# Expert results fetched in the experts' stage, four loads of both results a token, weighted and added by two engines, stored in four pieces

## Chip, cores and metric

One core of one Trainium2 chip runs the whole network as one program. The metric is the device time of one execution in microseconds (us). A core has TensorE (matmuls; PE in the profile, its weight loads PEld), VectorE (DVE), ScalarE (ACT), GpSimd (POOL) and SyncE (SP), each with an instruction queue of its own, and DMA engines that move data between DRAM and the on-chip memory (SBUF). Engines wait for each other by semaphores.

## The reference

Four layers of a vision model on 4 x 256 = 1024 tokens of 192 float32 features. Three of its blocks send each token to experts: `moe1` (8 experts, the two best for each token), `switch` (16 experts, the best one, with a limit of 64 tokens an expert and image) and `moe3` (as `moe1`, other functions). Around them stand attention blocks and layer norms.

```python
h = h + _L1_ffn_ref(_layernorm(h, axis=-1), ...)   # moe1: two experts a token, gelu
h = h + _L2_attn_ref(_layernorm(h, axis=-1), ...)
h = h + _L2_ffn_ref(_layernorm(h, axis=-1), ...)   # switch: one expert a token, relu
h = h + _L3_attn_ref(_layernorm(h, axis=-1), ...)
h = h + _L3_ffn_ref(_layernorm(h, axis=-1), ...)   # moe3: two experts a token, silu
return h
# inside moe1 and moe3: out[token] = weight1 * expert_a(x[token]) + weight2 * expert_b(x[token])
```

What a block of experts adds to a token is a weighted sum of one or two rows of 192 numbers.

## The kernel before

Tokens lie on the 128 partitions, in 8 tiles (`t`) of 128 tokens; the residual `c.H` is [128, 8, 192] in SBUF. A pair of tiles is called q or n, 0 to 3.

The program is a row of stages. `stage` opens a `Block`, in which each engine runs its own part, and at the block's end all engines meet at a barrier (line 110 in the profile): each runs a DRAIN and signals, GpSimd gathers the signals after its own DRAIN and releases all. Then GpSimd clears the semaphores of the stage before (line 109) beside the work of the next one.

A block of experts runs as three stages. In the first (`route_top2`, or `switch_route`) the router chooses experts, the normalised tokens are written to DRAM (`token_rows`, by `write_rows`; for two experts a token two copies, one after the other, tokens 0 to 1023 and again 0 to 1023), and each pair of token and expert gets a place; `pair_ids` holds the row number of each pair. In the second (`experts_in_blocks`) 23 blocks of 128 places are worked through: GpSimd gathers their rows (line 1748), TensorE, ScalarE and VectorE do the expert's two matmuls, and GpSimd scatters the results to DRAM (`returned_rows`, line 2079). There SyncE only loads each block's second weights (line 2090), and its queue is empty from the last of them on. After the last block VectorE has, in switch alone, the `meanwhile` part: an addition over all of `c.H` and eight `scalar_tensor_tensor` (lines 2421 and 2423).

In the third stage `Returned.load` (line 2022) makes SyncE wait until all scatters have landed and then load the results, for each pair of tiles one load a result; each pair has a semaphore, `back0` to `back3`. After moe1 and switch that stage is `norm_and_turn`: VectorE adds a pair's results to `c.H` (`add_tile`, lines 2223 and 2427: one `scalar_tensor_tensor` a tile and result, which multiplies by the token's weight and adds, each held until the one before is done), takes its statistics (lines 221 to 224), ScalarE the square root (line 230, `deviation`), and then VectorE normalises the pair before (line 239); TensorE transposes the result. ScalarE begins that stage by loading the square root's table (line 192, `load_table`, with a tiny activation). After moe3 the third stage is `hand_out`, with no norm: VectorE adds, and SyncE stores `c.H` to the output in two halves (line 2982).

The first weights of the experts lie in `c.wres` (`experts_w` in the profile), 16 places wide; moe1 and moe3 use the first 8.

Of the kernel before, what the change touches and what calls it, by code (L numbers as in the profile page):

```python
# [24 lines left out]
P = 128  # L25
# [4 lines left out]
D = 192  # L30
# [173 lines left out]
class Norm:  # L204
# [60 lines left out]
    def scalar_part(self, act, jobs):  # L265

        load_table(self.c, ACT.Sqrt)
        for q in range(3):
            self.deviation(act, q)
        mine = [key for key in jobs.by("s") if key[0] == "norm"]  # L270
        for key in mine:
            if key[1] == 0:
                self.take(act, jobs, key)
        self.deviation(act, 3)
        for key in mine:
            if key[1] > 0:
                self.take(act, jobs, key)
# [15 lines left out]
def norm_and_turn(c, X, XN, XT, width, eps, gain=None, shift=None, returned=None):  # L293

    nc = c.nc
    with ExitStack() as mem:
        with stage(nc, JOB_SEMS + NORM_SEMS) as (block, s):
            jobs = Jobs(c, s, Norm.turns(width))
            norm = Norm(c, mem, s, X, XN, XT, width, eps, gain, shift)
            if returned:  # L300
                block.sync(returned.load)

            @block.vector
            def _(dve):
                step = Steps(dve, s["vector_step"])
                for q in range(4):
                    if returned:
                        for t in (2 * q, 2 * q + 1):
                            returned.add_tile(dve, step, t)
# [6 lines left out]
            def _(act):  # L316
                norm.scalar_part(act, jobs)
# [361 lines left out]
def constants(c, block, s):  # L679
# [4 lines left out]
    def _(pool):  # L684
# [3 lines left out]
        nc.gpsimd.iota(c.pair_ids[:, :], pattern=[[P, 2 * NT]], base=RETURNS, channel_multiplier=1,  # L688
# [1067 lines left out]
def write_rows(c, eng, k, rows):  # L1756

    eng.dma_start(c.token_rows[k * T:(k + 1) * T, :].rearrange("(t p) d -> p t d", p=P), rows[:, :, :]).then_inc(
# [250 lines left out]
class Returned:  # L2009


    def __init__(self, c, outs, K, add):
        self.c, self.outs, self.K, self.add = c, outs, K, add

    def load(self, sp):

        c = self.c
        sp.wait_ge(c.soft["returned"], c.soft_at["returned"])
        rows = c.returns[RETURNS:RETURNS + 2 * T, :].rearrange("(k t p) d -> p t k d", p=P, k=2)
        for n in range(4):  # L2020
            for k in range(self.K):
                sp.dma_start(self.outs[:, 2 * n:2 * n + 2, k, :], rows[:, 2 * n:2 * n + 2, k, :]).then_inc(  # L2022
                    c.soft[f"back{n}"], 16)

    def add_tile(self, dve, step, t):

        dve.wait_ge(self.c.soft[f"back{t // 2}"], self.c.soft_at[f"back{t // 2}"])  # L2027
        self.add(step, t)
# [16 lines left out]
def experts_in_blocks(c, name, route, K, E, func, b1=False, affine=None, meanwhile=None, load_next=(), b2=None):  # L2045
# [9 lines left out]
    with ExitStack() as mem:  # L2055
# [9 lines left out]
        for n in range(4):  # L2065
            c.soft_at[f"back{n}"] += 16 * K
        wres_done = c.wres_at
        expert_of = lambda b: block_expert.rearrange("p (b one) -> p b one", one=1)[0:1, b, :]
        with stage(nc, "turned rows_turned w1_copied hidden_ready hidden_taken outputs_ready outputs_taken vector_step "
# [15 lines left out]
            def _(sp):  # L2085
                for b in range(BLOCKS):
# [3 lines left out]
                    sp.dma_start(r2[b % RING2][:, :, :], w2[e]).then_inc(s[f"w2_in{b % RING2}"], 16)  # L2090

# [118 lines left out]
def top2_ffn(c, name, router, func, eps, then, b1=False, affine=None, load_experts_in_route=None, load_next=(), b2=None):  # L2210

    nc = c.nc
    with ExitStack() as mem:
        gate = [mem.enter_context(nc.sbuf_tensor(f"{name}_gate{k}", [P, NT], F32)) for k in range(2)]
        with ExitStack() as rows:
            route = Route(c, name, rows)
            route_top2(c, router, gate, route, eps, load_experts_in_route)
            experts_in_blocks(c, name, route, 2, 8, func, b1, affine, load_next=load_next, b2=b2)
        outs = mem.enter_context(nc.sbuf_tensor(name + "_outs", [P, NT, 2, D], F32))

        def add(step, t):
            for k in range(2):
                step.then(nc.vector.scalar_tensor_tensor(c.H[:, t, :], outs[:, t, k, :], gate[k][:, t:t + 1], c.H[:, t, :],  # L2223
                                                         ALU.mult, ALU.add))

        then(Returned(c, outs, 2, add))
# [177 lines left out]
def switch_ffn(c, then):  # L2404
# [5 lines left out]
    with ExitStack() as mem:  # L2410
# [14 lines left out]
        def add(step, t):  # L2425

            step.then(nc.vector.scalar_tensor_tensor(c.H[:, t, :], outs[:, t, 0, :], keep[:, t:t + 1], c.H[:, t, :],
                                                     ALU.mult, ALU.add))

        experts_in_blocks(c, "switch", route, 1, SE, ACT.Relu, meanwhile=meanwhile)  # L2430
        then(Returned(c, outs, 1, add))
# [533 lines left out]
def hand_out(c, returned, out, out_done):  # L2965

    with stage(c.nc, "vector_step added") as (block, s):
        @block.vector
        def _(dve):
            step = Steps(dve, s["vector_step"])  # L2970
            for g in range(2):
# [188 lines left out]
```

## Time and profile before

| what | us |
|---|---|
| median of 3 runs | 1263.88 (1263.51 to 1264.08) |
| the profiled execution, whole | 1266.35 |
| its span, first to last instruction | 1264.60 |
| TensorE busy | 1034.8 (82%) |
| VectorE busy | 523.3 (41%) |
| ScalarE busy | 370.3 (29%) |
| GpSimd busy | 286.4 (23%) |

The profile is one execution; its times are counted from the first instruction. Busy shares are means over stages that differ: TensorE is near full inside the expert stages and mostly idle between them. Such a gap is read from the timeline of its own stretch, which gives for each group of instructions its start, its length, how many there were, and in brackets how long its engine was idle before and what ended that.

### The profile page before, as it was taken

The page shows a single profiled execution, that of the slowest core. Times are in us where ns is not written, and L with a number is a line of the kernel's source. Part 1 is how long each engine was busy: PE and PEld are TensorE (multiplying, and loading weights), DVE is VectorE, ACT ScalarE, POOL GpSimd, SP SyncE. Part 2 cuts the span into 40 slices and gives each one's busy share as a digit, 9 for nine tenths or more (in the row PEclk, how much of TensorE's full clock was granted, in tenths as well). Part 3 has the DMA queues.
Part 4 walks back from the last instruction along what each step waited for, and adds up shares of the span by engine and source line. Part 5 has one row for each costly group of instructions (what it writes and reads, how often), then busy time and mean ns, then how long its engine had stood idle before and what let it go on. Part 6 is the DMA issues. An engine that isn't in the chain of part 4 may idle for free. (4 is left out here: it accounts for less than half of the span.)

```text
span 1264.6 us, 21987 instructions
## 1 busy us (share of the span) xinstructions
PE 1034.8 (82%) x8683; PEld 814.6 (64%) x8683; DVE 523.3 (41%) x1276; ACT 370.3 (29%) x854; POOL 286.4 (23%) x324
## 2 busy tenths in 40 slices
PE   7788888798998999846998489649994899639993
PEld 7566475554657889736997254539992455529993
DVE  0483774454145367541221561532225154541222
ACT  0434534223333422213433221212221244403320
POOL 1100695311002000223542000034422000133431
PEclk9888988799997799857999599659996989659997
DMA  9500000000000000095752591035542500134552
GB/s 367 160 1 1 0 1 1 3 1 1 1 0 2 3 3 4 2 227 163 237 170 83 118 203 29 25 101 172 162 136 70 112 1 1 49 101 126 173 158 95
DMA packets 44357, 103.17 MB, mean 82 GB/s; under 512 B 6624, under 2 KB 25120, under 8 KB 44128
## 3 DMA queue, kind: packets, MB, share of 16 engines
q1 hardware_dynamic: 31408, 77.59, 21.5%
q0 software_dynamic: 7248, 16.03, 4.8%
q10 hardware_dynamic: 5600, 8.15, 2.3%
q8 instruction: 70, 1.15, 0.4%
q14 instruction: 31, 0.25, 0.1%
HBM read 90.25 MB, written 11.50 MB: 80 GB/s over the span
## 5 line engine op out<-in xcount | busy, mean ns | idle before, releaser
L2132 PE MATMUL psum<-moe_w,moe_hidden 128*128 128x192 f32 x552 | 99.4, 331 | 0.0
L248 PE MATMUL psum<-ident,normed 128*96 128x128 f32 (+1 forms) x168 | 34.9, 337 | 78.1 <-DVE normed L239 64.6
L2132 PEld LDWEIGHTS psum<-moe_w,moe_hidden 128*128 128x128 f32 x552 | 88.6, 190 | 2.9
L248 PEld LDWEIGHTS psum<-ident,normed 128*96 128x96 f32 (+1 forms) x168 | 20.8, 154 | 90.5 <-DVE normed L239 49.4
L2079 POOL DMA_INDIRECT returned_rows<-moe_rows,moe_goes_to x46 | 46.7, 1015 | 133.0 <-DVE moe_rows L2204 69.0
L2117 PE MATMUL psum<-moe_rowsT,moe_w 128*128 128x128 f32 x552 | 71.4, 280 | 0.0
L2117 PEld LDWEIGHTS psum<-moe_rowsT,moe_w 128*128 128x128 f32 x552 | 69.6, 197 | 0.3
L2175 ACT ACTIVATE moe_hidden<-psum,moe_w 128x128 f32<-128x128 f32 x138 | 38.1, 375 | 59.8 <-PE psum L2122 59.8
L1748 POOL DMA_INDIRECT moe_rows<-token_rows,moe_source x46 | 45.7, 993 | 32.4 <-issue 25.0
L2132 PE MATMUL psum<-switch_w,switch_hidden 128*128 128x192 f32 x276 | 49.7, 331 | 0.0
L2189 DVE COPY moe_w<-experts_w 128x1158 f32 (+1 forms) x46 | 35.0, 762 | 27.4 <-issue 16.8
L230 ACT ACTIVATE rstd<-mv,eps 128x2 f32<-128x2 f32 x56 | 16.2, 294 | 102.6 <-DVE mv L224 102.6
L2132 PEld LDWEIGHTS psum<-switch_w,switch_hidden 128*128 128x128 f32 x276 | 44.3, 190 | 1.5
L2122 PE MATMUL psum<-moe_rowsT,moe_w 64*128 64x128 f32 x552 | 43.4, 290 | 0.0
L2204 DVE TENSOR_SCALAR moe_rows<-psum 128x192 f32<-128x192 f32 x23 | 8.2, 357 | 84.7 <-PE psum L2132 84.7
L2204 DVE TENSOR_SCALAR switch_rows<-psum 128x192 f32<-128x192 f32 x23 | 8.2, 358 | 84.4 <-PE psum L2132 84.4
L2170 ACT ACTIVATE switch_hidden<-psum 128x384 f32<-128x384 f32 x46 | 20.1, 488 | 78.2 <-PE psum L2122 78.2
L2200 DVE TENSOR_TENSOR moe_rows<-psum,moe_b 128x192 f32<-128x192 f32 x23 | 8.2, 358 | 83.4 <-PE psum L2132 83.4
L2170 ACT ACTIVATE moe_hidden<-psum 128x384 f32<-128x384 f32 x46 | 20.1, 488 | 72.6 <-PE psum L2122 72.6
L2101 PE MATMUL psum<-ident,moe_rows 128*128 128x128 f32 x46 | 15.0, 326 | 31.9 <-DMA moe_rows<-token_rows,moe_source 17.0
L2079 POOL DMA_INDIRECT returned_rows<-switch_rows,switch_goes_to x23 | 24.5, 1064 | 68.7 <-DVE switch_rows L2204 68.7
L2781 DVE TENSOR_REDUCE att_negmax<-psum 128x4 f32<-128x1024 f32 x24 | 29.2, 1222 | 24.3 <-PE psum L2723 16.3
(487 smaller groups left out, 2346.1 us busy)
## 6 DMA issues: line engine op xcount, KB each, us to landing
moe_w<-moe_w_dram SPq DMA_DIRECT2D x46, 576.0 KB, 3.9
switch_w<-switch_w_dram SPq DMA_DIRECT2D x23, 576.0 KB, 3.9
experts_w<-moe_w_dram SPq DMA_DIRECT2D x2, 2304.0 KB, 15.1
experts_w<-switch_w_dram SPq DMA_DIRECT2D x1, 4608.0 KB, 25.5
experts_w<-switch_w_dram SPq DMA_DIRECT2D x3, 1536.0 KB, 38.3
patches<-patches_dram ACTq DMA_DIRECT2D x8, 512.0 KB, 12.3
patches<-patches_dram SPq DMA_DIRECT2D x8, 512.0 KB, 18.9
moe_outs<-returned_rows SPq DMA_DIRECT2D x16, 192.0 KB, 3.7
```

The lines of the kernel that those rows point to most:

```text
L230: self.c.nc.scalar.activation(self.rstd[:, 0, z], self.mv[:, z, 1], ACT.Sqrt, bias=self.eps).then_inc(self.s["norm_std"], 1)
L248: last = pe.transpose(jobs.bank(key)[0:n, i * P:(i + 1) * P], self.XN[:, 2 * q + i, lo:lo + n], self.c.ident[:, :])
L1748: self.c.nc.gpsimd.indirect_dma_start(self.xs[:, b, :], None, self.c.token_rows, at).then_inc(self.c.soft[f"rows_in{b // 2}"], 16)
L2079: nc.gpsimd.indirect_dma_start(c.returns, at, xs[:, b, :], None).then_inc(soft["returned"], 16)
L2117: pe.matmul(banks[half][:, i * P:(i + 1) * P], r1[u][:, m * P:(m + 1) * P], xT[:, b % RINGX, 0, :], start=(i == 0), stop=False, skip_group ...
L2122: last = pe.matmul(banks[half][:, i * P:(i + 1) * P], r1[u][r, FF + i * P:FF + (i + 1) * P], xT[r, b % RINGX, 1, :], start=False, stop=(i ...
L2132: last = pe.matmul(c.bank[2 * u][:, 0:D], hid[b % 2][:, m, :], r2[b % RING2][:, m, :], start=(m == 0), stop=(m == FT - 1))
L2170: last = nc.scalar.activation(hid[b % 2][:, 3 * half:3 * half + 3, :].rearrange("p m n -> p (m n)"), src[:, 0:HALF], func)
L2175: last = nc.scalar.activation(hid[b % 2][:, m, :], src[:, i * P:(i + 1) * P], func, bias=r1[u][:, FF + HALF + m:FF + HALF + m + 1])
L2189: nc.vector.tensor_copy(r1[b % RING][:, 0:width], c.wres[:, 0:E, 0:width][:, e, :]).then_inc(s["w1_copied"], 1)
L2204: nc.vector.tensor_scalar(xs[:, b, :], c.bank[2 * (b % RING)][:, 0:D], 1.0, None, ALU.mult).then_inc(s["outputs_taken"], 1)
L2781: nc.vector.tensor_reduce(dst, two_banks(("s", j)).rearrange("p x (i k) -> p x i k", i=TPB), AX.X, ALU.max, negate=True).then_inc(s["vecto ...
```

## The change

The loads go into the experts' stage, at the end of SyncE's part there. The rows of a token's two results now lie side by side in `returned_rows` and `token_rows` (row 2 x token + k), so that one load brings both results of a pair of tiles, four loads in all. They go into the half of `c.wres` that eight experts leave free; in switch to a tile of their own, as before. The weighting is divided: ScalarE multiplies the first result by its weight, in place (`scale`, a new `Identity` activation with the weight as its scale), VectorE adds the weighted second result as before, now for two tiles with no wait between them, and then the scaled first one for both tiles in one addition of 128x384 (`add`). With one expert a token only ScalarE's multiplication and that addition remain. In `norm_and_turn` ScalarE's `scale` for pair 0 comes right behind `load_table`, and that of pair q + 1 ahead of the square root of pair q. `hand_out` gets a part for ScalarE and stores four quarters instead of two halves.

```diff
--- before.py
+++ after.py
@@ -262,10 +262,14 @@
             ins = nc.scalar.activation(dst, src, ACT.Identity, bias=self.shift[0:n, p:p + 1], scale=self.gain[0:n, p:p + 1])
         ins.then_inc(self.s["vector_took" if by_vector else "scalar_took"], 1)
 
-    def scalar_part(self, act, jobs):
+    def scalar_part(self, act, jobs, returned=None):
 
         load_table(self.c, ACT.Sqrt)
+        if returned:
+            returned.scale(act, self.s, 0)
         for q in range(3):
+            if returned:
+                returned.scale(act, self.s, q + 1)
             self.deviation(act, q)
         mine = [key for key in jobs.by("s") if key[0] == "norm"]
         for key in mine:
@@ -294,19 +298,16 @@
 
     nc = c.nc
     with ExitStack() as mem:
-        with stage(nc, JOB_SEMS + NORM_SEMS) as (block, s):
+        with stage(nc, JOB_SEMS + NORM_SEMS + "scaled ") as (block, s):
             jobs = Jobs(c, s, Norm.turns(width))
             norm = Norm(c, mem, s, X, XN, XT, width, eps, gain, shift)
-            if returned:
-                block.sync(returned.load)
 
             @block.vector
             def _(dve):
                 step = Steps(dve, s["vector_step"])
                 for q in range(4):
                     if returned:
-                        for t in (2 * q, 2 * q + 1):
-                            returned.add_tile(dve, step, t)
+                        returned.add(dve, step, s, q)
                     norm.moments(dve, step, q)
                     if q:
                         norm.rows(dve, step, q - 1)
@@ -314,7 +315,7 @@
 
             @block.scalar
             def _(act):
-                norm.scalar_part(act, jobs)
+                norm.scalar_part(act, jobs, returned)
 
             @block.tensor
             def _(pe):
@@ -685,7 +686,7 @@
         nc.gpsimd.memset(c.full[:, :], 1.0)
         nc.gpsimd.memset(c.tri[:, :], 1.0).then_inc(s["tri_full"], 1)
         nc.gpsimd.memset(c.before[:, :, :], float(P)).then_inc(s["before_full"], 1)
-        nc.gpsimd.iota(c.pair_ids[:, :], pattern=[[P, 2 * NT]], base=RETURNS, channel_multiplier=1,
+        nc.gpsimd.iota(c.pair_ids[:, :], pattern=[[1, 2], [2 * P, NT]], base=RETURNS, channel_multiplier=2,
                        allow_small_or_imprecise_dtypes=True)
         nc.gpsimd.iota(c.lanes[:, :], pattern=[[1, P]], base=1, channel_multiplier=0,
                        allow_small_or_imprecise_dtypes=True)
@@ -1755,7 +1756,7 @@
 
 def write_rows(c, eng, k, rows):
 
-    eng.dma_start(c.token_rows[k * T:(k + 1) * T, :].rearrange("(t p) d -> p t d", p=P), rows[:, :, :]).then_inc(
+    eng.dma_start(c.token_rows.rearrange("(t p k) d -> p t k d", p=P, k=2)[:, :, k, :], rows[:, :, :]).then_inc(
         c.soft["rows_out"], 16)
 
 
@@ -2009,23 +2010,37 @@
 class Returned:
 
 
-    def __init__(self, c, outs, K, add):
-        self.c, self.outs, self.K, self.add = c, outs, K, add
+    def __init__(self, c, outs, gates):
+        self.c, self.outs, self.gates = c, outs, gates
 
     def load(self, sp):
 
-        c = self.c
+        c, K = self.c, len(self.gates)
         sp.wait_ge(c.soft["returned"], c.soft_at["returned"])
-        rows = c.returns[RETURNS:RETURNS + 2 * T, :].rearrange("(k t p) d -> p t k d", p=P, k=2)
+        rows = c.returns[RETURNS:RETURNS + 2 * T, :].rearrange("(t p k) d -> p t k d", p=P, k=2)
         for n in range(4):
-            for k in range(self.K):
-                sp.dma_start(self.outs[:, 2 * n:2 * n + 2, k, :], rows[:, 2 * n:2 * n + 2, k, :]).then_inc(
-                    c.soft[f"back{n}"], 16)
-
-    def add_tile(self, dve, step, t):
-
-        dve.wait_ge(self.c.soft[f"back{t // 2}"], self.c.soft_at[f"back{t // 2}"])
-        self.add(step, t)
+            sp.dma_start(self.outs[:, 2 * n:2 * n + 2, :, :], rows[:, 2 * n:2 * n + 2, 0:K, :]).then_inc(
+                c.soft[f"back{n}"], 16)
+
+    def scale(self, act, s, q):
+
+        act.wait_ge(self.c.soft[f"back{q}"], self.c.soft_at[f"back{q}"])
+        for t in (2 * q, 2 * q + 1):
+            self.c.nc.scalar.activation(self.outs[:, t, 0, :], self.outs[:, t, 0, :], ACT.Identity,
+                                        scale=self.gates[0][:, t:t + 1]).then_inc(s["scaled"], 1)
+
+    def add(self, dve, step, s, q):
+
+        c, nc = self.c, self.c.nc
+        dve.wait_ge(c.soft[f"back{q}"], c.soft_at[f"back{q}"])
+        for gate in self.gates[1:]:
+            for t in (2 * q, 2 * q + 1):
+                mark = nc.vector.scalar_tensor_tensor(c.H[:, t, :], self.outs[:, t, 1, :], gate[:, t:t + 1], c.H[:, t, :],
+                                                      ALU.mult, ALU.add)
+                step.mark(mark) if t % 2 == 0 else step.then(mark)
+        dve.wait_ge(s["scaled"], 2 * q + 2)
+        h = c.H[:, 2 * q:2 * q + 2, :]
+        step.then(nc.vector.tensor_tensor(h, h, self.outs[:, 2 * q:2 * q + 2, 0, :], ALU.add))
 
 
 def load_experts(c, sp, name, E, b1=False):
@@ -2042,7 +2057,7 @@
         sp.dma_start(W[:, 0:E, FF + FF // 2:WROW], by_expert(c.w[name + "_b1"])).then_inc(c.wres_in, 16)
 
 
-def experts_in_blocks(c, name, route, K, E, func, b1=False, affine=None, meanwhile=None, load_next=(), b2=None):
+def experts_in_blocks(c, name, route, K, E, func, b1=False, affine=None, meanwhile=None, load_next=(), b2=None, returned=None):
 
 
     nc = c.nc
@@ -2063,7 +2078,7 @@
         soft = c.soft
         c.soft_at["returned"] += 16 * BLOCKS
         for n in range(4):
-            c.soft_at[f"back{n}"] += 16 * K
+            c.soft_at[f"back{n}"] += 16
         wres_done = c.wres_at
         expert_of = lambda b: block_expert.rearrange("p (b one) -> p b one", one=1)[0:1, b, :]
         with stage(nc, "turned rows_turned w1_copied hidden_ready hidden_taken outputs_ready outputs_taken vector_step "
@@ -2088,6 +2103,7 @@
                     if b >= RING2:
                         sp.wait_ge(s["outputs_ready"], b - RING2 + 1)
                     sp.dma_start(r2[b % RING2][:, :, :], w2[e]).then_inc(s[f"w2_in{b % RING2}"], 16)
+                returned.load(sp)
 
             @block.tensor
             def _(pe):
@@ -2212,18 +2228,13 @@
     nc = c.nc
     with ExitStack() as mem:
         gate = [mem.enter_context(nc.sbuf_tensor(f"{name}_gate{k}", [P, NT], F32)) for k in range(2)]
+        outs = c.wres.rearrange("p e w -> p (e w)")[:, 8 * WROW:8 * WROW + 2 * NT * D].rearrange("p (t k d) -> p t k d", t=NT, k=2)
+        returned = Returned(c, outs, gate)
         with ExitStack() as rows:
             route = Route(c, name, rows)
             route_top2(c, router, gate, route, eps, load_experts_in_route)
-            experts_in_blocks(c, name, route, 2, 8, func, b1, affine, load_next=load_next, b2=b2)
-        outs = mem.enter_context(nc.sbuf_tensor(name + "_outs", [P, NT, 2, D], F32))
-
-        def add(step, t):
-            for k in range(2):
-                step.then(nc.vector.scalar_tensor_tensor(c.H[:, t, :], outs[:, t, k, :], gate[k][:, t:t + 1], c.H[:, t, :],
-                                                         ALU.mult, ALU.add))
-
-        then(Returned(c, outs, 2, add))
+            experts_in_blocks(c, name, route, 2, 8, func, b1, affine, load_next=load_next, b2=b2, returned=returned)
+        then(returned)
 
 
 TTT = 512
@@ -2422,13 +2433,9 @@
             for t in range(NT):
                 nc.vector.scalar_tensor_tensor(c.H[:, t, :], NM[:, t, :], drop[:, t:t + 1], c.H[:, t, :], ALU.mult, ALU.add)
 
-        def add(step, t):
-
-            step.then(nc.vector.scalar_tensor_tensor(c.H[:, t, :], outs[:, t, 0, :], keep[:, t:t + 1], c.H[:, t, :],
-                                                     ALU.mult, ALU.add))
-
-        experts_in_blocks(c, "switch", route, 1, SE, ACT.Relu, meanwhile=meanwhile)
-        then(Returned(c, outs, 1, add))
+        returned = Returned(c, outs, [keep])
+        experts_in_blocks(c, "switch", route, 1, SE, ACT.Relu, meanwhile=meanwhile, returned=returned)
+        then(returned)
 
 
 def switch_route(c, NM, best, drop, keep, route):
@@ -2964,23 +2971,26 @@
 
 def hand_out(c, returned, out, out_done):
 
-    with stage(c.nc, "vector_step added") as (block, s):
+    with stage(c.nc, "vector_step scaled added") as (block, s):
+        @block.scalar
+        def _(act):
+            for q in range(4):
+                returned.scale(act, s, q)
+
         @block.vector
         def _(dve):
             step = Steps(dve, s["vector_step"])
-            for g in range(2):
-                for t in range(4 * g, 4 * g + 4):
-                    returned.add_tile(dve, step, t)
+            for q in range(4):
+                returned.add(dve, step, s, q)
                 dve.engine_nop().then_inc(s["added"], 1)
 
         @block.sync
         def _(sp):
-            returned.load(sp)
             rows = out.rearrange("b (t p) d -> p (b t) d", p=P)
-            for g in range(2):
-                sp.wait_ge(s["added"], g + 1)
-                sp.dma_start(rows[:, 4 * g:4 * g + 4, :], c.H[:, 4 * g:4 * g + 4, :]).then_inc(out_done, 16)
-            sp.wait_ge(out_done, 32)
+            for q in range(4):
+                sp.wait_ge(s["added"], q + 1)
+                sp.dma_start(rows[:, 2 * q:2 * q + 2, :], c.H[:, 2 * q:2 * q + 2, :]).then_inc(out_done, 16)
+            sp.wait_ge(out_done, 64)
 
 
 ROWS = [("conv_b", DT), ("tok_out_b0", DT), ("tok_out_b1", DT), ("tok_ff2_b0", DT), ("tok_ff2_b1", DT),
```

## Rows read from the trace of the kernel before

**Rows 1.** Timeline at the end of moe1: start, length, engine, line, operation, idle before

```profile
690.42 0.97 POOL L2079 DMA_INDIRECT returned_rows<-moe_rows,moe_goes_to  x1 [0.98 <-DVE moe_rows L2200]
695.86 5.46 SPq L2022 DMA_DIRECT2D moe_outs<-returned_rows  x8
695.87 1.28 ACT L192 ACT_TABLE_LOAD   x1 [8.63 <-PEq L110]
697.17 0.20 ACT L192 ACTIVATE spare<-spare_in 128x1 f32<-128x1 f32 x1
700.35 1.78 DVE L2223 SCALAR_TENSOR_TENSOR residual<-moe_outs,moe_gate,residual 128x192 f32<-128x192 f32 x4 [10.21 <-DMA moe_outs<-returned_rows]
702.16 0.36 DVE L221 BATCH_NORM_STATS2 stats<-residual 128x6 f32<-128x192 f32 x1
```

**Rows 2.** Instructions of line 110, 690 to 696 us: durations (ns), first and last start

```profile
L110 POOLq DRAIN  x1: 5443/5443/5443, 690.2 to 690.2; - x1
```

**Rows 3.** Timeline at the end of switch

```profile
952.92 2.23 POOL L2079 DMA_INDIRECT returned_rows<-switch_rows,switch_goes_to  x1 [0.98 <-DVE switch_rows L2204]
...
954.34 2.72 DVE L2423 SCALAR_TENSOR_TENSOR residual<-sw_normed,sw_drop,residual 128x192 f32<-128x192 f32 x8
959.04 1.92 SPq L2022 DMA_DIRECT2D sw_outs<-returned_rows  x4
...
960.35 0.20 ACT L192 ACTIVATE spare<-spare_in 128x1 f32<-128x1 f32 x1
961.56 0.87 DVE L2427 SCALAR_TENSOR_TENSOR residual<-sw_outs,sw_keep,residual 128x192 f32<-128x192 f32 x2 [4.50 <-DMA sw_outs<-returned_rows]
962.47 0.36 DVE L221 BATCH_NORM_STATS2 stats<-residual 128x6 f32<-128x192 f32 x1
```

**Rows 4.** Instructions of line 110, 952.5 to 959 us

```profile
L110 POOLq DRAIN  x1: 6122/6122/6122, 952.7 to 952.7; - x1
```

**Rows 5.** Timeline at the end of moe3, to the end of the program

```profile
1245.88 0.97 POOL L2079 DMA_INDIRECT returned_rows<-moe_rows,moe_goes_to  x1 [0.98 <-DVE moe_rows L2204]
1250.74 3.97 SPq L2022 DMA_DIRECT2D moe_outs<-returned_rows  x8
1254.04 1.78 DVE L2223 SCALAR_TENSOR_TENSOR residual<-moe_outs,moe_gate,residual 128x192 f32<-128x192 f32 x4 [8.43 <-DMA moe_outs<-returned_rows]
1256.13 5.42 DVE L2223 SCALAR_TENSOR_TENSOR residual<-moe_outs,moe_gate,residual 128x192 f32<-128x192 f32 x12 [0.31 <-DMA moe_outs<-returned_rows]
```

**Rows 6.** Instructions of line 110, 1245.6 to 1250.7 us

```profile
L110 POOLq DRAIN  x1: 4859/4859/4859, 1245.7 to 1245.7; - x1
```

**Rows 7.** Landings, issue to landing (us): last scatters, stores; tiles moe_outs, sw_outs (min/median/max)

```profile
returned_rows<-moe_rows,moe_goes_to POOLq DMA_INDIRECT x1, 2.3
returned_rows<-switch_rows,switch_goes_to POOLq DMA_INDIRECT x1, 3.6
out_dram<-residual SPq DMA_DIRECT2D x2, 384.0 KB, 2.6
DMA to landing us min/median/max: 2.5/3.7/4.4
DMA to landing us min/median/max: 2.5/3.0/3.1
```

**Rows 8.** Timeline elsewhere and groups by line: instructions nearest to the new ones

```profile
1086.98 0.98 ACT L2851 ACTIVATE normed<-residual,first_scaled_mean,rstd 128x192 f32<-128x192 f32 x2 [1.32 <-DVE first_scaled_mean L2881]
800.60 0.35 ACT L2469 ACTIVATE sw_square<-normed 128x192 f32<-128x192 f32 x1
1088.50 0.55 DVE L2887 TENSOR_TENSOR residual<-residual,normed 128x384 f32<-128x384 f32 x1
L230 ACT ACTIVATE rstd<-mv,eps 128x2 f32<-128x2 f32 x56 | 16.2, 294 | 102.6 <-DVE mv L224 102.6
```

**Rows 9.** Timeline of ScalarE in moe3's experts: the stage's only table load, then both functions

```profile
1138.94 1.28 ACT L2170 ACT_TABLE_LOAD   x1
...
1144.77 0.56 ACT L2156 ACTIVATE moe_rowsT<-psum,moe_affine 128x256 f32<-128x256 f32 x1
```

**Rows 10.** Stretches: us, busy of PE, PEld, DVE, ACT, POOL, granted clock, DMA, GB/s

```profile
715.00:720.00 5.00, 3.96 (x6) 1.75 (x6) 0.42 (x1) 0.16 (x1) 0.00 (x0) 0.50 0.63 130
975.00:980.00 5.00, 5.00 (x7) 1.90 (x7) 2.38 (x2) 0.69 (x1) 2.46 (x2) 0.50 0.96 219
```

**Rows 11.** Timeline at the start of moe1's experts

```profile
571.06 0.18 PEld L2101 LDWEIGHTS psum<-ident,moe_rows 128*128 128x128 f32 x1 [9.86 <-DMA moe_rows<-token_rows,moe_source]
```

## The prediction, made before the change was run

> **What bounds the kernel now.** Three places matter, the ends of the three expert stages (moe1, switch, moe3), and they are a chain of hand-overs, not an engine that is full. I read the timeline of each first, then the rows of the stage's closing barrier (line 110), then the landing times of the transfers, and last the nearest rows for the instructions that are new.
>
> At the end of moe1 [rows 1] TensorE has stopped and everything hangs on one thread: the last scatter is issued by GpSimd at 690.42, ScalarE and SyncE both begin the next stage at 695.86, VectorE's first addition is at 700.35 (10.2 us idle). The scatter lands 2.3 us after its issue [rows 7] (the same figure in moe1 and moe3), so at 692.7. The barrier opens only when GpSimd's DRAIN ends, 690.2 + 5.44 = 695.6 [rows 2]. So the results lie in DRAM for 3.1 us before SyncE may ask for them, because `Returned.load` stands behind the barrier. Switch is alike [rows 3, 4]: landed at 952.92 + 3.6 = 956.5, DRAIN ends at 952.7 + 6.12 = 958.8, loads from 959.04: 2.5 us. moe3 too [rows 5, 6]: landed 1248.2, DRAIN ends 1250.5, loads from 1250.74: 2.5 us. After that VectorE sets the pace: four `scalar_tensor_tensor` a pair of tiles in 1.78 us plus 0.03, each held for the one before.
>
> **The change part by part.** *The loads move ahead of the barrier.* SyncE has nothing queued behind its last w2 load, so its wait for `returned` holds back only its own arrival at the barrier. Four issues take 1.92 us [rows 3] from 0.06 after the landing: 692.8 to 694.7, 956.6 to 958.5, 1248.3 to 1250.2. GpSimd's DRAIN ends 0.9, 0.3 and 0.3 us later, so it still opens the barrier and covers the four issues; I cost them at nothing. If that cover is gone, each stage pays the overhang. In moe1 one of the eight issues took so long that eight need 5.46 instead of some 4 us [rows 1]; if that stall of 1.5 us falls on the four, SyncE comes to the barrier at 696.2, 0.6 us late.
>
> *One load of both results in place of two.* The bytes are the same, the runs twice as long. A single 192 KB load lands after 2.5 us at best [rows 7], the present two of a pair after 1254.04 - 1250.74 = 3.3 us [rows 5]; I take 3.1, nearer to the pair because the bytes are the pair's. Later pairs follow at the present distance: the last of eight, issued at about 1254.2, lands 4.4 us later [rows 7], at 1258.6, so (1258.6 - 1254.0) / 3 = 1.5 us a pair.
>
> *The new ScalarE step.* The nearest row is the same function on the same shape with one operand more: two tiles in 0.98 us (first of [rows 8]). The other end is a squaring without a per-row operand, 0.35 a tile (second of [rows 8]). I take 0.98. The price of this step is its place: in a norm stage it stands behind `load_table`, 1.28 + 0.20 us [rows 1].
>
> *VectorE.* Per pair it keeps two of four `scalar_tensor_tensor`, the first of them without a wait behind it: eight unwaited ones fill 2.72 us, 0.33 each [rows 3]. So 0.33 + 0.45, then one 128x384 addition of 0.55 + 0.04 (third of [rows 8]): 1.37 in place of 1.81. With one result a token (switch) it is 0.59 in place of 0.90.
>
> Here the trace weighs against a rule. The Trainium skill, "VectorE: DVE Perf Modes", section "The DRAIN you can't avoid", says that leaving out the semaphore between VectorE instructions gains nothing. The trace does not agree: 0.33 us without the wait, 0.45 with it [rows 3, 5]. By the rule each pair would cost 0.12 us more and the forecast would be some 0.5 us higher.
>
> *moe1.* ScalarE is ready for the first pair at 697.37, after the table load (the data are there at 695.9): scaled at 698.35, added at 698.95, statistics from 699.0 in place of 702.16 [rows 1]: 3.15 us. The three later pairs save 0.44 each, 1.3. In them ScalarE needs 0.98 for scaling and 0.29 for the deviation (fourth of [rows 8]) while VectorE needs 1.37 for adding alone, so ScalarE is not the bound. **4.4 us.**
>
> *switch.* Data at 959.1, ScalarE ready only at 960.35 + 0.20 = 960.55 [rows 3], scaled 961.55, added 962.15 against 962.43 now: 0.3. Three later pairs save 0.3 each. **1.2 us.** The table load eats most of the earlier fetch here; it is what is late next.
>
> *moe3.* No norm, so no table load. Landings 1251.4, 1252.9, 1254.5, 1256.0. First pair: scaled 1252.4, added 1253.0. The later ones need 0.98 on ScalarE and 0.59 on VectorE after their landing, since the 0.78 on VectorE lies beside the scaling: 1254.5, 1256.1, 1257.6. Now it is 1256.13 + 5.42 = 1261.55 [rows 5]: 3.9 us. The last store holds 192 KB, not 384. The larger lands after 2.6 us, a 192 KB load after 2.5 at best [rows 7], which would be worth nothing; 384 KB take a queue that is full 1.5 us (the distance of the pairs), so the missing half could be worth 0.75. I take 0.5. The three earlier stores are issued on SyncE, which has nothing else to do. **4.4 us**, bounds 3.3 and 5.3.
>
> *Sides that I cost at nothing.* Interleaving the two copies of the token rows keeps the number and size of the runs. In moe1's route those writes share a stretch in which the DMA engines are the bound (TensorE waits 9.86 us for the first gathered rows [rows 11]), so a slower write would be paid: 0 to 0.7 us. One semaphore more to clear in three stages lies on GpSimd beside other work. The reordered `iota` has as many elements. The clock falls to 1.2 GHz in each gap and TensorE works at that level for some 5 us when the next stage starts [rows 10]; a gap that is shorter by some us can end that sooner or later: +/-1 us.
>
> Sum: 4.4 + 1.2 + 4.4 = 10.0 us. The profiled execution took 1266.35 us (span 1264.60 and 1.75 around it), 2.5 above the median of 1263.88; so 1256.35 in a profile of that kind, and **1253.9** against the median. The best ends, with 0.35 a scaled tile (0.3 less in each norm stage), give 4.7 + 1.5 + 5.3 = 11.5; the worst, with SyncE 0.6 late at both norm stages and 0.7 for the writes, 3.8 + 0.6 + 3.3 - 0.7 = 7.0; with the clock 1251.4 to 1257.9.
>
> **The rivals.** *A: the barrier moves with the loads (slower).* The DRAIN ends 2.3 to 2.9 us after the scatter has landed, and nothing shows what it waits for in that time. If it waits until the DMA engines are quiet, SyncE's loads now hold it: barriers when the last pair has landed, at 700.4, 961.2 and 1255.9, all data there. Then moe1: 1.48 of table load, 0.98, 0.59, so statistics at 703.5, 1.3 later than now, less 1.3 from the later pairs: 0. Switch: 964.3, 1.9 later than 962.43, less 0.9: +1.0. moe3: 1255.9 + 1.57 + 3 x 1.37 = 1261.6, less 0.5: -0.5. Together +0.5 us, and if the 2.3 us stay on top in each stage, 1271. It decides once the three barriers come together 10 us later than now. For it: the gap after the landing. Against: it was the same 2.3 in two stages whose scatters took different times to issue, as a fixed time after GpSimd's own last work would. Chance 0.10, 1264 to 1271.
>
> *B: table loads.* If the scaling function were not in the square root's table, the norm stages would reload at each turn, at 1.28 us, seven a stage: 2 x 9 us slower, about 1272. Against it: in moe3 the same function alternates with the expert function on one load [rows 9]. Chance 0.02.
>
> The Trainium skill, "ScalarE: Activation LUTs", section "Rules for kernel authors", speaks against the change: multiplications belong on VectorE, not ScalarE. The rows agree that ScalarE is no faster at it, 0.98 a pair against 0.91 [rows 5, 8]; the gain is that both run side by side.
>
> *C: the earlier fetch is hidden anyway.* If SyncE's stall hits its tail in each stage, or the first pair lands later than 3.3 us behind short queues, moe1 and switch keep only the shorter additions (1.3 + 0.9) and moe3 gives 3.3: 5.5 us, 1258.4. For it: the stall is seen once, the margin is 0.3 us in two stages. Against: DRAIN and landing are steady. Chance 0.13.
>
> **How the numbers follow.** Forecast 0.75, A 0.10, B 0.02, C 0.13. The forecast's own range with C is 1251 to 1259; I widen its low end by half a us for the clock: 1250.5 to 1259, which leaves out A, B and a little of both sides. A measurement here can tell 0.2%, 2.5 us, from no change. Faster: 0.75 + 0.13 = 0.88. A splits into 0.05 same and 0.05 slower, B is slower: 0.05 and 0.07.
>
> **What would show it.** Loads beginning within 0.1 us of the last scatter's landing, ahead of the barrier, and a barrier still at the end of GpSimd's DRAIN, with 4.9 to 6.1 us of DRAIN (else A). In the norm stages ScalarE's first scaling right behind the table load and VectorE waiting for it. 1.37 us (0.59 in switch) per later pair. In moe3 additions paced by landings, the last ending about 6.4 us after the first landing. The forecast is wrong if DRAIN grows, if table loads appear that were not there before, or if the token rows' writes delay moe1's first gather.

## The result and the profile after

The changed kernel takes 1254.74 us (median of 4; 1253.0 to 1255.64), the kernel before 1263.98 beside it: ratio 0.9925, 95% interval 0.9906 to 0.9943. That is 9.2 us faster (7.2 to 11.9 by the interval); 10.0 were forecast, to 1253.9. Its profiled execution took 1254.31 us, with a span of 1252.6.

The timeline of the changed kernel at the end of moe1, which answers to [rows 1]:

```profile
690.42 0.97 POOL L2094 DMA_INDIRECT returned_rows<-moe_rows,moe_goes_to  x1 [0.98 <-DVE moe_rows L2216]
692.75 1.92 SPq L2022 DMA_DIRECT2D experts_w<-returned_rows  x4
695.87 1.28 ACT L192 ACT_TABLE_LOAD   x1 [8.63 <-PEq L110]
696.11 0.74 DVE L2038 SCALAR_TENSOR_TENSOR residual<-experts_w,moe_gate,residual 128x192 f32<-128x192 f32 x2 [5.97 <-DMA experts_w<-returned_rows]
697.16 0.20 ACT L192 ACTIVATE spare<-spare_in 128x1 f32<-128x1 f32 x1
697.27 1.47 ACT L2029 ACTIVATE experts_w<-experts_w,moe_gate 128x192 f32<-128x192 f32 x4
698.17 0.56 DVE L2043 TENSOR_TENSOR residual<-residual,experts_w 128x384 f32<-128x384 f32 x1 [1.31 <-ACT experts_w L2029]
698.76 0.36 DVE L221 BATCH_NORM_STATS2 stats<-residual 128x6 f32<-128x192 f32 x1
...
699.58 0.71 DVE L2038 SCALAR_TENSOR_TENSOR residual<-experts_w,moe_gate,residual 128x192 f32<-128x192 f32 x2
...
699.90 0.79 ACT L2029 ACTIVATE experts_w<-experts_w,moe_gate 128x192 f32<-128x192 f32 x2
700.33 0.56 DVE L2043 TENSOR_TENSOR residual<-residual,experts_w 128x384 f32<-128x384 f32 x1
700.92 0.36 DVE L221 BATCH_NORM_STATS2 stats<-residual 128x6 f32<-128x192 f32 x1
```

Line 110 of the changed kernel at the ends of moe1, switch and moe3, which answers to [rows 2, 4, 6]:

```profile
L110 POOLq DRAIN  x1: 5443/5443/5443, 690.2 to 690.2; - x1
...
L110 POOLq DRAIN  x1: 6121/6121/6121, 949.5 to 949.5; - x1
...
L110 POOLq DRAIN  x1: 4859/4859/4859, 1238.4 to 1238.4; - x1
```

SyncE issues its loads at 692.75, 2.3 us after the last scatter's issue, and is done at 694.67, 1.0 us before GpSimd's DRAIN ends (690.2 + 5.44). All three DRAINs are as long as before. So the loads cost nothing and the barrier stays; but the first addition still waits, now for ScalarE: table load, activation, then the scaling at 697.27. The statistics start at 698.76 in place of 702.16.

The same timeline at the end of switch and of moe3, which answers to [rows 3, 5]:

```profile
953.32 1.92 SPq L2022 DMA_DIRECT2D sw_outs<-returned_rows  x4
955.83 1.28 ACT L192 ACT_TABLE_LOAD   x1 [9.98 <-PEq L110]
957.12 0.20 ACT L192 ACTIVATE spare<-spare_in 128x1 f32<-128x1 f32 x1
957.23 1.47 ACT L2029 ACTIVATE sw_outs<-sw_outs,sw_keep 128x192 f32<-128x192 f32 x4
958.12 0.56 DVE L2043 TENSOR_TENSOR residual<-residual,sw_outs 128x384 f32<-128x384 f32 x1 [4.28 <-ACT sw_outs L2029]
...
1241.03 1.92 SPq L2022 DMA_DIRECT2D experts_w<-returned_rows  x4
1244.08 0.80 ACT L2029 ACTIVATE experts_w<-experts_w,moe_gate 128x192 f32<-128x192 f32 x2 [9.25 <-DMA experts_w<-returned_rows]
...
1245.63 4.95 SPq L2992 DMA_DIRECT2D out_dram<-residual  x4
...
1247.29 0.80 ACT L2029 ACTIVATE experts_w<-experts_w,moe_gate 128x192 f32<-128x192 f32 x2 [1.39 <-DMA experts_w<-returned_rows]
...
1249.57 0.56 DVE L2043 TENSOR_TENSOR residual<-residual,experts_w 128x384 f32<-128x384 f32 x1
```

In switch ScalarE alone is waited for: table load, its activation, the scaling. In moe3 ScalarE's scalings follow the landings: pairs are first used 3.05, 4.07, 6.26 and 7.24 us after the first issue.

The table gives the length of each stage in the profiled execution, from the release of the barrier (line 110) at its start to that at its end, in us; the last stage runs to the end of the program. The fourth column is the sum of the first three against before. "Next" is the stage behind moe1's norm (layer 2's fast-weight attention, `test_time_training`). The last column is the difference of the medians, against before on the same chip.

| kernel | moe1's norm | switch's norm | last | three, against before | next | median, against before |
|---|---|---|---|---|---|---|
| before | 20.05 | 14.45 | 13.90 | 0 | 84.30 | 0 |
| changed | 15.33 | 12.98 | 9.06 | -11.0 | 85.90 | -9.2 |
| e1_fetch_late | 18.28 | 14.88 | 12.11 | -3.1 | 85.99 | -2.5 |
| e2_vector_alone | 15.66 | 12.06 | 10.72 | -10.0 | 84.80 | -8.6 |
| e3_half_store | 15.33 | 12.98 | 9.44 | -10.6 | 85.59 | -10.5 |
| e4_layout_only | 19.77 | 14.75 | 14.00 | +0.1 | 84.52 | -0.3 |
| e5_early_only | 15.62 | 11.98 | 10.39 | -10.4 | 84.26 | -8.5 |
| e6_table_later | 14.05 | 11.61 | 9.63 | -13.1 | 86.13 | -10.9 |
| e7_changed_again | 15.32 | 12.98 | 9.18 | -10.9 | 85.53 | -9.5 |
| e8_table_later_again | 13.95 | 11.60 | 9.63 | -13.2 | 86.32 | -11.3 |

The three stages gained 11.0 us, and the next stage lost 1.6. That would make 9.4, near the 9.2 measured, but other stages differ between the two traces as well, some of them with the very same instructions; the part on the clock below takes that up.

### The profile page after: what moved, and what is told of

It is laid out like the page before. It is cut to its first block and busy times, and to the rows that moved or that the text cites. A ratio compares the mean times of both kernels' runs of the same rounds, so it can differ in the third digit from the quotient of the medians.

```text
span 1252.6 us, 21996 instructions
## 1 busy us (share of the span) xinstructions
PE 1035.4 (83%) x8683; PEld 814.4 (65%) x8683; DVE 519.3 (41%) x1264; ACT 379.1 (30%) x878; POOL 286.6 (23%) x324
## 5 line engine op out<-in xcount | busy, mean ns | idle before, releaser
L248 PEld LDWEIGHTS psum<-ident,normed 128*96 128x96 f32 (+1 forms) x168 | 20.9, 153 | 84.8 <-DVE normed L239 43.2
L2220 DVE TENSOR_SCALAR switch_rows<-psum 128x192 f32<-128x192 f32 x23 | 8.2, 358 | 84.8 <-PE psum L2148 84.8
L368 PE MATMUL psum<-convw,patches 128*128 128x128 f32 x256 | 32.0, 292 | 8.8 <-DMA patches<-patches_dram 8.6
```

What stands on the lines that cost most here:

```text
L248: last = pe.transpose(jobs.bank(key)[0:n, i * P:(i + 1) * P], self.XN[:, 2 * q + i, lo:lo + n], self.c.ident[:, :])
L368: last = pe.matmul(c.bank[t][:, 0:DT], patches[:, k, t * P:(t + 1) * P], convw[:, k, :], start=(k == 0), stop=(k == STEPS - 1))
L2220: nc.vector.tensor_scalar(xs[:, b, :], c.bank[2 * (b % RING)][:, 0:D], 1.0, None, ALU.mult).then_inc(s["outputs_taken"], 1)
```

## The experiments

**e1_fetch_late: the changed kernel with its loads back behind the barrier.** It tells what the early fetch is worth by itself, against rival C.

```diff
-                returned.load(sp)          # experts_in_blocks, end of SyncE's part
+            if returned:                   # norm_and_turn
+                block.sync(returned.load)
+            returned.load(sp)              # hand_out, ahead of the stores
```

> The changed kernel with its four loads put back behind the barrier, at the start of the next stage; all else as changed. My theory: the early fetch is the largest part. The first pair then lands some 3.1 us (switch 2.5) after the barrier instead of about 0.3 us after it or before it; in the norm stages 1.5 us of that lie beside the table load. Loss against the changed kernel: moe1's norm stage 1.6 us (15.3 to 16.9 from barrier to barrier), switch's 1.0 (13.0 to 14.0), the last stage 2.4 (9.1 to 11.5); together 5.0, so about 1259.7. Rival (the fetch is hidden anyway, and the gain comes from adding on two engines): under 1 us lost, about 1255.5.

Measured: 1262.32 us, ratio 0.9984 (0.9972 to 0.9996). The stages lose 2.95, 1.90 and 3.05 us of what the change gained, 7.9 together. The timeline of e1 shows why it is more than the distance by which the loads move:

```profile
695.51 3.27 SPq L2024 DMA_DIRECT2D experts_w<-returned_rows  x4
695.52 1.28 ACT L192 ACT_TABLE_LOAD   x1 [8.63 <-PEq L110]
...
699.86 0.80 ACT L2031 ACTIVATE experts_w<-experts_w,moe_gate 128x192 f32<-128x192 f32 x2 [2.84 <-DMA experts_w<-returned_rows]
...
958.27 2.27 SPq L2024 DMA_DIRECT2D sw_outs<-returned_rows  x4
```

The four issues take 3.27 and 2.27 us here, 1.92 ahead of the barrier (one issue alone took 1.81), and the first pair of moe1 is there 4.35 us after the first issue, not 3.3. ScalarE waits 2.84 us for it behind its table load. The early fetch carries most of the gain, and rival C falls.

**e2_vector_alone: the changed kernel with VectorE doing all the weighting.** It tells what the two engines are worth, and whether multiplications belong on VectorE.

```diff
-            returned.scale(act, self.s, 0)      # and the other calls of scale
-        dve.wait_ge(s["scaled"], 2 * q + 2)
-        step.then(nc.vector.tensor_tensor(h, h, self.outs[:, 2 * q:2 * q + 2, 0, :], ALU.add))
+            for k, gate in enumerate(self.gates):
+                step.then(nc.vector.scalar_tensor_tensor(c.H[:, t, :], self.outs[:, t, k, :], gate[:, t:t + 1], ...
```

> The changed kernel with the weighting and adding on VectorE alone, each instruction held for the one before, as it was; fetch, four loads and quarter stores as changed. My theory: in the norm stages ScalarE's table load holds up the first pair, so VectorE alone starts earlier and loses it later: moe1 -0.8 on the first pair and +0.45 on each of three, +0.5; switch -1.9 and 3 x 0.3, -1.0; the last stage +1.2, since four pairs at 1.8 us are longer than the landings. Together +0.7, about 1255.4. Rival (two engines are a main source of the gain): 3 us or more lost, 1258 or above.

Measured: 1256.21 us, ratio 0.9935 (0.9918 to 0.9952). The stages change by +0.33, -0.92 and +1.66, so by the traces the division is worth 1.1 us in the three together, and in switch it costs; +0.5, -1.0 and +1.2 were expected. The medians do not tell the two kernels apart: the intervals of the ratios overlap. Its timeline:

```profile
694.69 1.28 ACT L192 ACT_TABLE_LOAD   x1 [8.62 <-PEq L110]
694.78 1.78 DVE L2034 SCALAR_TENSOR_TENSOR residual<-experts_w,moe_gate,residual 128x192 f32<-128x192 f32 x4 [5.82 <-DMA experts_w<-returned_rows]
...
954.03 1.28 ACT L192 ACT_TABLE_LOAD   x1 [9.98 <-PEq L110]
954.14 0.87 DVE L2034 SCALAR_TENSOR_TENSOR residual<-sw_outs,sw_keep,residual 128x192 f32<-128x192 f32 x2 [2.10 <-DMA sw_outs<-returned_rows]
```

VectorE begins 0.1 us after ScalarE's table load does, and does not wait for it. In switch that is worth more than the shorter additions of all four pairs; in moe1 the two nearly cancel, and only in the last stage, without a table load, is the division a plain gain.

**e3_half_store: the changed kernel with the final store in two halves.**

```diff
-                dve.engine_nop().then_inc(s["added"], 1)
+                if q % 2:
+                    dve.engine_nop().then_inc(s["added"], 1)
-            for q in range(4):             # stores of 2 tiles
+            for g in range(2):             # stores of 4 tiles
```

> The changed kernel with the output stored in two halves instead of four quarters. My theory: the last store is twice as long, +0.5 us in the last stage (9.1 to 9.6), about 1255.2. Rival (the early quarters slow the fetch of the later pairs, whose landings stood 2.2 us apart in the middle): the last pair lands earlier and the stage is as long as before or shorter, 8.6 to 9.1.

Measured: 1254.31 us, ratio 0.9915 (0.9896 to 0.9934), not to be told from the changed kernel's. The last stage is 9.44 us, 0.38 longer. Its timeline of the end (the program ends at 1253.9):

```profile
1241.98 1.92 SPq L2022 DMA_DIRECT2D experts_w<-returned_rows  x4
...
1247.88 0.80 ACT L2029 ACTIVATE experts_w<-experts_w,moe_gate 128x192 f32<-128x192 f32 x2 [0.68 <-DMA experts_w<-returned_rows]
...
1250.29 0.56 DVE L2043 TENSOR_TENSOR residual<-residual,experts_w 128x384 f32<-128x384 f32 x1
```

From the end of the last addition to the end of the program it takes 3.05 us, in the changed kernel 1252.6 - 1250.13 = 2.47: the smaller last store gives 0.6. But the third pair comes 5.9 us after the first load's issue here, where no store has been issued yet, and 6.26 to 6.85 us in the four traces of the changed kernel, e6, e7 and e8, where one has, 4.5 to 4.6 us after the first load: part is given back. That the store is the only thing that holds up the later pairs is not shown: in moe1, where no store runs, the last of the four loads lands 7.9 us after the first issue, in moe3 7.2 (changed kernel).

**e4_layout_only: the kernel before with the interleaved rows, and nothing else.**

```diff
-        nc.gpsimd.iota(c.pair_ids[:, :], pattern=[[P, 2 * NT]], base=RETURNS, channel_multiplier=1,
+        nc.gpsimd.iota(c.pair_ids[:, :], pattern=[[1, 2], [2 * P, NT]], base=RETURNS, channel_multiplier=2,
...
-    eng.dma_start(c.token_rows[k * T:(k + 1) * T, :].rearrange("(t p) d -> p t d", p=P), rows[:, :, :]).then_inc(
+    eng.dma_start(c.token_rows.rearrange("(t p k) d -> p t k d", p=P, k=2)[:, :, k, :], rows[:, :, :]).then_inc(
```

> The kernel before with the two results (and the two copies of a token's row) side by side in DRAM, nothing else: eight loads behind the barrier, VectorE alone. My theory: nothing, 1264.0 within 0.7 us, and moe1's experts begin within 0.5 us of 571.0. Rival (writes 1536 bytes apart are slower, and the stretch in moe1's route is bound by DMA): they begin 0.5 to 2 us later, and the kernel is slower by as much. A rival on the other side: interleaving alone makes the loads faster and gives 1 us or more.

Measured: 1264.53 us, ratio 0.9998 (0.9988 to 1.0009). TensorE's first load of a weight in moe1's experts, the row that answers to [rows 11]:

```profile
571.43 0.18 PEld L2101 LDWEIGHTS psum<-ident,moe_rows 128*128 128x128 f32 x1 [9.83 <-DMA moe_rows<-token_rows,moe_source]
```

The wait is 9.83 us, 9.86 before, and the three stages together differ by 0.1 us. The layout neither costs nor gains anything that shows.

**e5_early_only: the kernel before with its eight loads (four in switch) in the experts' stage, in moe1 and moe3 into the free half of `c.wres` as in the change; layout in DRAM, VectorE alone and half stores as before.** It tells whether the rest of the change is dispensable.

```diff
-                block.sync(returned.load)       # norm_and_turn; in hand_out too
+                returned.load(sp)               # experts_in_blocks, end of SyncE's part
```

> The kernel before with its loads moved ahead of the barrier and nothing else: still one load a result (eight in moe1 and moe3, four in switch), VectorE alone, halves stored. My theory: eight issues take 4.0 us after the landing and outlast GpSimd's DRAIN, so the barrier in moe1 comes some 1 us later and in moe3 some 1.7 us later; in switch it stays. Adding then begins 3.4 us earlier than before in moe1, 2.5 in switch, and the last stage ends 1.9 earlier: 7.8 in all, about 1256.2. Rival (one load in place of two is cosmetic and the barrier stays with the DRAIN): 9.6 us, 1254.4.

Measured: 1256.56 us, ratio 0.9934 (0.9921 to 0.9948). The three stages are 10.4 us shorter, but the experts' stages ahead of two of them are longer, 125.78 in place of 124.82 in moe1 and 125.43 in place of 124.24 in moe3. Its timeline at both places, and line 110:

```profile
687.68 0.97 POOL L2077 DMA_INDIRECT returned_rows<-moe_rows,moe_goes_to  x1 [0.98 <-DVE moe_rows L2199]
690.03 3.97 SPq L2020 DMA_DIRECT2D experts_w<-returned_rows  x8
694.40 1.28 ACT L192 ACT_TABLE_LOAD   x1 [9.89 <-PEq L110]
694.45 1.78 DVE L2218 SCALAR_TENSOR_TENSOR residual<-experts_w,moe_gate,residual 128x192 f32<-128x192 f32 x4 [7.04 <-PEq L110]
...
1239.13 3.97 SPq L2020 DMA_DIRECT2D experts_w<-returned_rows  x8
```

```profile
L110 POOLq DRAIN  x1: 5443/5443/5443, 687.4 to 687.4; - x1
```

GpSimd is done at 692.8, SyncE only at 694.0, and the next stage starts at 694.4. Eight issues outlast the DRAIN; this is the cover whose loss the prediction priced. Four issues keep it. With it the early fetch alone, in the three stages and the two ahead, is worth 10.4 - 2.1 = 8.3 us, where 7.8 was expected.

**e6_table_later and e8_table_later_again: the changed kernel with the first two pairs scaled ahead of the table load. e7_changed_again: the changed kernel once more, beside e8.**

```diff
-        load_table(self.c, ACT.Sqrt)
         if returned:
             returned.scale(act, self.s, 0)
+            returned.scale(act, self.s, 1)
+        load_table(self.c, ACT.Sqrt)
         for q in range(3):
-            if returned:
-                returned.scale(act, self.s, q + 1)
             self.deviation(act, q)
+            if returned and q < 2:
+                returned.scale(act, self.s, q + 2)
```

> The changed kernel with ScalarE's scaling of pairs 0 and 1 put ahead of the load of the square root's table in the norm stages. My theory: the table load is what the first pair waits for; without it ahead the first addition ends 1.3 us earlier in moe1 (stage 15.3 to 14.0) and 1.45 in switch (13.0 to 11.5), about 1252.0. Rival (the first pair is bound by something else, or the table load shows up again behind the scaling): stages as long as now, 1254.7.

> The changed kernel once more, as the partner on the same chip for the next run. Its three stages should again be 15.3, 13.0 and 9.1 us from barrier to barrier (to the end for the last), and its time about 1254.7; what differs between its traces should be the stretches at the low clock in the stages between.

> The kernel with the table load behind two scalings once more, beside the changed kernel. My theory: its stages are 2.6 us shorter in sum, and the time follows on average: some 2 us below the changed kernel, 1252.5; that the first comparison showed 0.6 is the spread of the clock's low stretches in the stages between. Rival: the gain is taken back each time by a longer low-clock stretch behind the shorter gap: within 0.7 us of the changed kernel, with more low-clock time in the two stages that follow the norms.

Measured: e6 1254.15 us, ratio 0.9913 (0.9899 to 0.9926); 1252.0 was expected, so the median missed although the stages came out as expected. Together on another chip, e7 1254.31, ratio 0.9928 (0.9913 to 0.9944), and e8 1252.54, ratio 0.9919 (0.9902 to 0.9936). The timeline of e8:

```profile
694.30 1.70 ACT L2030 ACTIVATE experts_w<-experts_w,moe_gate 128x192 f32<-128x192 f32 x4 [8.64 <-PEq L110]
...
695.21 0.56 DVE L2044 TENSOR_TENSOR residual<-residual,experts_w 128x384 f32<-128x384 f32 x1
695.80 0.36 DVE L221 BATCH_NORM_STATS2 stats<-residual 128x6 f32<-128x192 f32 x1
696.02 1.28 ACT L192 ACT_TABLE_LOAD   x1
...
1244.01 0.80 ACT L2030 ACTIVATE experts_w<-experts_w,moe_gate 128x192 f32<-128x192 f32 x2 [1.86 <-DMA experts_w<-returned_rows]
```

The scaling runs on the table that is there, the load moves under VectorE's statistics, and both norm stages lose 1.3 to 1.4 us in both traces, as expected. The table load was what stood last. In the last stage, whose code is the changed kernel's, the third pair came later in both (in e8 1244.01 - 1237.16 = 6.85 us after the first issue, in the changed kernel 6.26, in e7 6.38); why was not tried. That and the next stage give back 0.8 us (e6 against the changed kernel) and 1.2 (e8 against e7). Beside e7 the median is 1.8 us lower; the intervals of the two ratios overlap. It is the fastest version seen, and the stages show its mechanism more surely than the medians its size.

## Why the prediction came out as it did

**The loads under the DRAIN: right.** First load 2.33 us after the last scatter's issue in moe1, as forecast; DRAIN unchanged; SyncE early at every barrier. Rival A falls: the DRAIN did not wait for SyncE's loads. Rival B falls too: each norm stage has one table load, as before. The stall of one issue that was feared on SyncE's tail did not come there, but in e1 behind the barrier.

**moe1, 4.4 forecast, 4.72 measured; switch, 1.2 and 1.47.** The first pair's statistics come 3.40 us earlier in moe1 (3.15 forecast). The table load gates them as forecast. The term that was mis-sized is ScalarE's: 0.98 us for scaling two tiles was taken from an activation with two operands a row; it measured 0.79. Its bounds, 2 x 0.35 and 0.98, held it. The Trainium skill, "ScalarE: Activation LUTs", section "What ACT_TABLE_LOAD costs", gives 186 ns + 0.833 ns an element, 93 ns for each operand a row, and an overlap of 93 ns back to back. For two tiles of 192 with one such operand that makes an estimate of 2 x 439 - 93 = 785 ns; the trace agrees with 0.79.

**VectorE: right.** From the start of a later pair's additions to its statistics it takes 1.34 us (699.58 to 700.92) and, for the other two pairs, 1.37, where 1.37 was forecast; in switch 0.56 to 0.58 for 0.59. The two `scalar_tensor_tensor` without a wait between them take 0.74, two with it 0.87 in e2. This is the place where the prediction set the trace against a rule of the Trainium skill ("VectorE: DVE Perf Modes", "The DRAIN you can't avoid"). That section also sends its reader on to "Two Vector instructions with no wait between them", on which instructions are held at all and which start earlier, and the two rows here agree with that.

**moe3, 4.4 forecast, 4.84 measured.** The first landing came after 3.05 us (3.1 forecast). The later landings are the term that was mis-sized here: they are not 1.5 us apart, as taken from the loads behind the barrier, but 1.0, 2.2 and 1.0, with the first store issued at 1245.63 in the wide gap. The last comes 0.4 earlier than forecast (7.24 after the first issue against 3.1 + 4.5), and the last addition ends after 9.10 us where 9.3 was forecast (1257.6 - 1248.3); VectorE, not the landing, ends it. The smaller last store gave 0.6 (0.5 forecast). Together that is 0.3 of the 0.44 us between forecast and measurement.

**The worth of the parts.** The prediction reckoned each stage from the times that it read behind the barrier, and so came out near without knowing what each part is worth. The expectation for e1 had to know it and missed: 5.0 us for the fetch alone, measured 7.9, since it let the loads behind the barrier issue and land as fast as those ahead of it. The division is worth 1.1.

On the rule that multiplications belong on VectorE (the Trainium skill, "ScalarE: Activation LUTs", "Rules for kernel authors"): the runs agree for switch, where VectorE alone is 0.92 us faster behind a table load, and do not for the last stage, where it is 1.66 slower.

**The clock, taken as zero with 1 us to both sides: missed in the stage behind moe1's norm.** The gain in the three stages was 1.0 us larger than forecast, the gain of the median 0.8 smaller. The two misses have opposite signs, so that the median came this near is in part luck. The stage behind moe1's norm took 85.90 us in place of 84.30, 1.6 us longer where at most 1 was allowed for the clock. The stretches of that stage (length, then busy of PE, PEld, DVE, ACT, POOL, granted clock, which is the share of TensorE's full clock that it was given, DMA share, GB/s), first of the kernel before:

```profile
715.84:800.14 84.30, 74.16 (x248) 42.31 (x248) 39.10 (x86) 17.21 (x32) 0.00 (x0) 0.95 0.58 112
```

of the changed kernel:

```profile
711.12:797.01 85.89, 76.38 (x248) 43.84 (x248) 39.28 (x86) 17.21 (x32) 0.00 (x0) 0.92 0.57 110
```

of e2:

```profile
710.28:795.08 84.80, 74.67 (x248) 42.28 (x248) 39.11 (x86) 17.22 (x32) 0.00 (x0) 0.94 0.58 112
```

and of e1:

```profile
713.73:799.71 85.98, 76.48 (x248) 43.87 (x248) 39.29 (x86) 17.21 (x32) 0.00 (x0) 0.92 0.57 110
```

The instructions are the same; TensorE's busy time and the granted clock differ. A mean of 0.92 between the levels 1.2 and 2.4 GHz (0.5 and 1.0) means 16% of the stage at the lower one, 0.95 means 10%. In all six traces with ScalarE's weighting the stage takes 85.5 to 86.3 us, e1 with its late fetch among them; in all four without it (before, e2, e4, e5) 84.3 to 84.8. Why the clock falls more there, and whether the weighting causes it or only shifts when the stage begins, was not tried and stays open.

Nor is it the only stage that the clock moved. The two profiled executions differ by 12.0 us, not 9.2; the prediction put 1256.35 us for a profiled execution like the first, and this one took 1254.31. The three stages behind switch's norm are 3.2 us shorter in the changed kernel's trace, with the same instructions at a higher granted clock. The third of them in the kernel before:

```profile
1078.18:1100.71 22.53, 13.38 (x64) 11.52 (x64) 16.56 (x64) 11.34 (x26) 3.44 (x1) 0.65 0.00 1
```

in the changed kernel:

```profile
1071.72:1092.82 21.10, 11.39 (x64) 9.47 (x64) 16.57 (x64) 11.34 (x26) 3.44 (x1) 0.77 0.00 1
```

and in e7, which is the changed kernel again:

```profile
1071.54:1093.91 22.37, 13.22 (x64) 11.39 (x64) 16.55 (x64) 11.34 (x26) 3.44 (x1) 0.65 0.00 1
```

So two executions of one kernel differ by 1.3 us in this stage alone. With the stage behind moe1's norm added to the three (and, for e5, its 2.1 us ahead of the barriers), the sums come within 1.1 us of the difference of the medians for every kernel of the table; but that is one stage picked out of many, and that it makes up the difference between 11.0 and 9.2 is not shown.

## What to carry to other kernels

A load whose data have landed while the barrier still waits for an engine's DRAIN can be issued ahead of a block's barrier for nothing, as long as its issues end before the engine that opens the barrier does; count issues, not bytes. When the first wait of a stage is taken away, look for what its other engines do first there (here a table load), and move that too. Dividing work over two engines is worth only what the slower start of the second leaves of it.

## What the runs showed of the hardware

- The same four loads take 1.92 us to issue ahead of the barrier and up to 3.27 right behind it, and the first pair lands up to 4.35 us after its issue in place of 3.3 (moe1, e1 against the changed kernel). In moe3 the two places do not differ in issue (1.92).
- GpSimd's DRAIN behind the last scatter lasts 5.44 us in moe1, 6.12 in switch and 4.86 in moe3, to within 0.001 us the same whether SyncE's loads run beside it or not.
- The stage behind moe1's norm, with unchanged instructions, takes 84.3 to 84.8 us in four traces, at a granted clock of 0.94 to 0.95, and 85.5 to 86.3 us in six, at 0.92. Another, of 22 us, differs by 1.3 us between two traces of the same kernel (0.77 and 0.65).
